# Two-layer attention and mixture-of-experts kernel: weights of later layers loaded during the first attention, expert choice moved into the main loop, 128-row spread

## The chip, the cores and the metric

The kernel runs on one core of a Trainium2 chip. The metric is the device time of one execution in microseconds (us), smaller is better. One more execution was recorded by the profiler; its span, instruction by instruction, is what the rows below come from.

## The reference, cut to what matters

`x` is 64 batches of 128 rows by 128 channels. Four sublayers are added to it one after the other. The change touches what prepares the first one, the second one, and what lies between them:

```python
x = x + L0_xattn(ctx, ctx, layernorm(x), mask, w_out, b_out)    # 16 heads of 8, 77 keys
x = x + L0_ffn(layernorm(x), router_w, correction_bias, ...)    # below
x = x + L1_xattn(ctx, layernorm(x), ...)                        # 16 heads of 64
x = x + L1_ffn(layernorm(x), w_gate, w_up, w_down)              # weights quantised by blocks of 32

# L0_ffn: 16 experts in 4 groups of 4, for every row of xf
scores = sigmoid(xf @ router_w.T); sb = scores + correction_bias
group_scores = (sum of the 2 best sb of each group)             # the best 2 groups stay
topk = (best 4 experts of the groups that stay, first index wins a tie)
w = scores[topk] / (scores[topk].sum() + 1e-20)
h = silu(xf @ gate_w[e]) * (xf @ up_w[e])                       # e over experts, 32 wide each
out = (silu(xf @ sg.T) * (xf @ su.T)) @ sd.T + sum_e w[e] * h[e] @ down_w[e]
```

## The kernel before

All of `x` stays in on-chip memory. The program is a row of blocks; a block gives each engine its own instruction stream, engines wait for each other by semaphores inside it, and all engines meet at its end. In order of time:

- **Load.** `load_and_prepare` calls `quantise_weights`. SyncE (SP) issues the three weights of the last layer, `ident`, then four quarters of `x`; ScalarE issues 16 other loads (`weights`), of which the largest are `wq`, `wk`, `wv` and `gate_up`. VectorE quantises the three weights of the last layer (7 steps each, L1479 to L1485). In a second block, which needs every load, TensorE makes 16 products of `wq` and `wk` (L207), ScalarE keeps them (L200) and rounds `wv` and `gate_up` (L196, L197), and VectorE takes row statistics of `x` (L218, four batches an iteration) and the low parts of `wv` and `gate_up`. None of these products, and neither `wv` nor `gate_up`, is read before the second sublayer.
- **Row scales.** `row_scales` turns statistics into mean and reciprocal deviation. It stands ahead of each sublayer.
- **First attention.** `attention0` runs over 64 batches. SP loads four masks at a time and one `ctx` per batch, three batches ahead.
- **Expert choice.** `route_all` has 16 groups of four batches. GpSimd normalises rows in two passes (L919, L921), TensorE transposes them (L901) and multiplies by the router (L907), ScalarE copies (L885, L886) and applies the sigmoid (L889). VectorE then chooses the experts of 16 batches at a time, in four parts: `route` (L942 to L1007) is a chain in which most steps wait for the one before.
- **Main loop of the feed-forward.** `ffn0` takes the 16 groups in software-pipelined steps (`pipelined_deep`). For j from 0 to 5 TensorE makes the gate and the up product of 128 hidden channels, each of three products of high and low halves (L48 to L50). ScalarE takes the sigmoid of the gate (L776), VectorE multiplies it with the gate (L726) and by the up product (L733). For j of 2 to 5 TensorE also spreads the expert weights over channels (L818, with 48 rows of contraction), VectorE multiplies by them (L720), and the down products of the group before follow (L827). VectorE forms the combined weights of the next group (L741), which TensorE transposes (L842).
- Then the second attention and the quantised feed-forward, which the change does not touch.

Of the kernel before, what the change touches and what calls it, by code (L numbers as in the profile page):

```python
# [28 lines left out]
ALU = mybir.AluOpType  # L29
# [133 lines left out]
def load_and_prepare(nc, dram, T, bank):  # L163

    NB = T["batches"]
    with ExitStack() as stack:
        core = Core(nc, stack)
        wq = core.sb("wq_by_dim", [64, 16, P], F32)
        wk = core.sb("wk_by_dim", [64, 16, P], F32)
        wv = core.sb("wv_raw", [P, 1024], F32)  # L170
        gu = core.sb("gate_up_raw", [P, 2, 6, P], F32)
        x_in = [core.sem(f"x_in{k}") for k in range(4)]
        w_in = core.sem("weights_in")
# [4 lines left out]
        prepared = core.sem("prepared")  # L178

        weights = [(T["headmask"], dram["headmask"]), (T["groupmask"], dram["groupmask"]),  # L180
                   (T["tri"], dram["tri"]), (T["expert_rows"], dram["expert_rows"]), (T["blockstart"], dram["blockstart"]),
                   (wq, dram["wq"].rearrange("(h d) c -> d h c", d=64)), (wk, dram["wk"].rearrange("(h d) c -> d h c", d=64)),
                   (wv, dram["wv"]), (gu, dram["gate_up"].rearrange("c (s j h) -> c s j h", s=2, j=6)),
                   (T["down"], dram["down"].rearrange("(j h) c -> h j c", h=P)), (T["router"], dram["router"]),
                   (T["w_out0"], dram["w_out0"]), (T["w_out1"], dram["w_out1"].rearrange("(j d) c -> d j c", d=P)),
                   (T["bout_row"][0:1, :], dram["b_out0"].unsqueeze(0)),
                   (T["router_bias"], dram["router_bias"].partition_broadcast(P)),
                   (T["ln_cols"], dram["ln_cols"])]
        quantise_weights(nc, dram, T, T["ffn1"], bank, x_in, weights, w_in)

        block = stack.enter_context(nc.Block())

        @block.scalar
        def _(act):
            act.wait_ge(w_in, 16 * len(weights))
            nc.scalar.copy(T["wv"][0][:, :], wv[:, :]).then_inc(wv_hi, 1)  # L196
            nc.scalar.copy(T["gate_up"][0][:, :, :, :], gu[:, :, :, :]).then_inc(gu_hi, 1)  # L197
# [3 lines left out]
            act.wait_ge(prepared, 1)  # L201

        @block.tensor
        def _(pe):
            pe.wait_ge(w_in, 16 * len(weights))
            for h in range(16):
                mm = pe.matmul(bank[h // 4][:, (h % 4) * P:(h % 4 + 1) * P], wq[:, h, :], wk[:, h, :], start=True, stop=True)  # L207
                if h % 4 == 3:
                    mm.then_inc(qk_done, 1)

        @block.vector
        def _(dve):
            def statistics(k):
# [5 lines left out]

            for k in range(3):  # L220
                statistics(k)
            dve.wait_ge(w_in, 16 * len(weights))
            nc.vector.tensor_copy(T["identb"][:, :], T["ident"][:, :])

            nc.vector.tensor_copy(T["onerow"][:, :, :], T["ident"][:, 0:16].unsqueeze(2).to_broadcast([P, 16, P]))
            nc.vector.tensor_copy(T["onerow_f"][:, :], T["ident"][:, 0:1].to_broadcast([P, P]))
            dve.wait_ge(wv_hi, 1)
            nc.vector.tensor_tensor(T["wv"][1][:, :], wv[:, :], T["wv"][0][:, :].bitcast(F32), ALU.subtract)
            dve.wait_ge(gu_hi, 1)
            nc.vector.tensor_tensor(T["gate_up"][1][:, :, :, :], gu[:, :, :, :], T["gate_up"][0][:, :, :, :].bitcast(F32),  # L230
                                    ALU.subtract).then_inc(prepared, 1)
            statistics(3)
# [64 lines left out]
def attention0(nc, dram, T, bank):  # L297
# [10 lines left out]
    with ExitStack() as stack:  # L308
# [53 lines left out]
        def _(sp):  # L362
# [13 lines left out]
            with sp.Fori(1, NB // 4) as i:  # L376
                sp.wait_ge(mask_ready, i)
                load_masks(i)
                for k in range(4):
                    load(4 * i + k, k, False)  # L380

# [269 lines left out]
def ffn0(nc, T, bank):  # L651
# [6 lines left out]
    NG = NB // 4  # L658
    with ExitStack() as stack:
        core = Core(nc, stack)  # L660
        xT_all = core.sb("f0_xT_all", [P, NG, 512], F32)
        above = core.sb("f0_weight", [P, NB, 16], F32)
        share = core.sb("f0_share", [P, NB, 1], F32)
        with ExitStack() as s:
            route_all(nc, Core(nc, s), T, bank, xT_all, above, share)

        rows_r = core.sb("f0_expert_rows_r", [48, 4, P], F32R)
# [5 lines left out]
        gate = core.sb("f0_gate_sigmoid", [P, 2, 512], F32)  # L673
        silu = core.sb("f0_silu", [P, 2, 512], F32)
        hidden = core.sb("f0_hidden", [P, 2, 6, 512], F32)

        rows_ready = core.sem("f0_expert_rows_ready")
        zeroed = core.sem("f0_zeroed")
# [9 lines left out]
        sigmoid_done = core.sem("f0_sigmoid_done")  # L688
# [6 lines left out]
        COMB, GATE, UP, SPREAD, Y = bank[0], bank[2:4], bank[4:6], (bank[1], bank[6]), bank[7]  # L695
        block = stack.enter_context(nc.Block())

        @block.gpsimd
        def _(pool):
            nc.gpsimd.memset(combine[:, :, :, :], 0.0).then_inc(zeroed, 1)  # L700

# [1316 lines left out]
```

## Time and profile before

| | |
|---|---|
| time, median of 3 runs | 2595.16 us (2591.68 to 2596.08) |
| time of the profiled execution | 2593.45 us |
| its span in the trace | 2591.7 us |
| TensorE matmul busy | 2333.9 us, 90% |
| VectorE busy | 1768.8 us, 68% |
| ScalarE busy | 1468.4 us, 57% |
| GpSimd busy | 800.0 us, 31% |

Stages in order of time follow one another without overlap, so each is read for itself. A busy share above is a mean over stages that wait for different things. "Granted clock" is the share of TensorE's full 2.4 GHz: 1.00 is 2.4 GHz and 0.50 is 1.2 GHz. Matmuls are pipelined, so the distance between two starts is the cost of the first, and its printed duration is longer than that.

### The profile page before, as it was taken

The page shows a single profiled execution, that of the slowest core. Times are in us where ns is not written, and L with a number is a line of the kernel's source. Part 1 is how long each engine was busy: PE and PEld are TensorE (multiplying, and loading weights), DVE is VectorE, ACT ScalarE, POOL GpSimd, SP SyncE. Part 2 cuts the span into 40 slices and gives each one's busy share as a digit, 9 for nine tenths or more (in the row PEclk, how much of TensorE's full clock was granted, in tenths as well). Part 3 has the DMA queues.
Part 4 walks back from the last instruction along what each step waited for, and adds up shares of the span by engine and source line. Part 5 has one row for each costly group of instructions (what it writes and reads, how often), then busy time and mean ns, then how long its engine had stood idle before and what let it go on. Part 6 is the DMA issues. An engine that isn't in the chain of part 4 may idle for free. (4 is left out here: it accounts for less than half of the span.)

```text
span 2591.7 us, 65241 instructions
## 1 busy us (share of the span) xinstructions
PE 2333.9 (90%) x20661; PEld 1964.1 (76%) x20661; DVE 1768.8 (68%) x4260; ACT 1468.4 (57%) x4173; POOL 800.0 (31%) x907
## 2 busy tenths in 40 slices
PE   1899998689997999999999999999999999988807
PEld 1677776657776888888888888888888888865407
DVE  4888887777776666666666666666666666567896
ACT  1566666322222666666666666666666666545965
POOL 0777776500000323333333333333333233250000
PEclk9999999589998999999999999999999999989958
DMA  5000000000000000000000000000000000000004
GB/s 138 19 14 15 12 14 7 0 1 0 0 0 3 6 5 5 5 5 4 4 5 5 5 5 5 5 5 5 4 4 5 5 5 4 5 0 0 0 0 130
DMA packets 54484, 29.64 MB, mean 11 GB/s; under 512 B 12529, under 2 KB 51954, under 8 KB 54434
## 3 DMA queue, kind: packets, MB, share of 16 engines
q1 hardware_dynamic: 49024, 25.02, 3.5%
q10 hardware_dynamic: 5410, 4.00, 0.7%
q8 instruction: 26, 0.43, 0.1%
q14 instruction: 24, 0.20, 0.0%
HBM read 20.61 MB, written 8.39 MB: 11 GB/s over the span
## 5 line engine op out<-in xcount | busy, mean ns | idle before, releaser
L1119 POOL TENSOR_TENSOR a_probs<-a_probs,a_rden 128x410 f32<-128x410 f32 x512 | 445.2, 870 | 991.4 <-DVE a_rden L1141 991.4
L1223 ACT ACTIVATE a_probs<-bank,a_negmax 128x205 f32<-128x205 f32 x1024 | 434.1, 431 | 430.5 <-DVE a_negmax L1135 429.2
L1176 DVE TENSOR_TENSOR a_g_lo<-bank,a_g_hi 128x512 fp32r<-128x512 f32 x256 | 177.1, 692 | 307.8 <-ACT a_g_hi L1251 246.3
L1135 DVE TENSOR_REDUCE a_negmax<-bank 128x2 f32<-128x410 f32 x512 | 297.1, 580 | 61.6 <-PE bank L50 60.4
L48 PE MATMUL bank<-a_kv_hi,a_g_hi 128*128 128x206 f32 x1024 | 303.5, 296 | 5.5 <-DVE a_g_lo L1176 2.4
L1307 PE MATMUL bank<-ident,a_probs 128*128 128x128 f32 (+1 forms) x2048 | 307.6, 272 | 0.0
L1339 PE MATMUL bank<-a_kv,wq_wk 128*128 128x128 f32 x2048 | 298.0, 289 | 0.8 <-DVE a_kv L1164 0.8
L1339 PEld LDWEIGHTS bank<-a_kv,wq_wk 128*128 128x128 f32 x2048 | 249.4, 192 | 44.3 <-issue 43.2
L50 PE MATMUL bank<-a_kv_hi,a_g_lo 128*128 128x206 f32 x1024 | 282.2, 276 | 0.0
L49 PE MATMUL bank<-a_kv_lo,a_g_hi 128*128 128x206 f32 x1024 | 282.0, 275 | 0.0
L1320 PE MATMUL bank<-a_turned_probs,a_v 128*64 128x128 f32 (+1 forms) x4096 | 281.4, 278 | 0.0
L1320 PEld LDWEIGHTS bank<-a_turned_probs,a_v 128*64 128x64 f32 (+1 forms) x4096 | 219.8, 136 | 41.0 <-issue 41.0
L48 PEld LDWEIGHTS bank<-a_kv_hi,a_g_hi 128*128 128x128 f32 x1024 | 195.8, 191 | 57.4 <-issue 43.6
L1307 PEld LDWEIGHTS bank<-ident,a_probs 128*128 128x128 f32 (+1 forms) x2048 | 226.0, 144 | 0.3 <-issue 0.2
L1147 DVE COPY a_turned_probs<-bank 128x512 f32<-128x512 f32 x320 | 218.3, 682 | 1.3 <-PE bank L1307 1.3
L1251 ACT CAST a_g_hi<-bank 128x512 fp32r<-128x512 f32 x256 | 151.8, 593 | 96.3 <-PE bank L1339 96.3
L1223 ACT ACTIVATION_READ_ACCUMULATOR a_probs<-bank,a_negmax 128x1 f32 x1024 | 204.3, 200 | 0.0
L1141 DVE RECIPROCAL a_rden<-a_den 128x2 f32<-128x2 f32 x512 | 85.0, 166 | 173.6 <-ACT a_probs L1223 171.5
L49 PEld LDWEIGHTS bank<-a_kv_lo,a_g_hi 128*128 128x128 f32 x1024 | 196.3, 192 | 5.0
L50 PEld LDWEIGHTS bank<-a_kv_hi,a_g_lo 128*128 128x128 f32 x1024 | 197.1, 192 | 0.0
L535 ACT COPY a_turned_probs<-bank 77x512 f32<-77x512 f32 x256 | 135.8, 581 | 87.7 <-PE bank L598 87.7
L776 ACT ACTIVATE f_gate_sigmoid<-bank 128x512 f32<-128x512 f32 x96 | 57.4, 597 | 198.4 <-PE bank L50 189.5
(294 smaller groups left out, 5039.1 us busy)
## 6 DMA issues: line engine op xcount, KB each, us to landing
a_ctx<-in_ctx SPq DMA_DIRECT2D x128, 38.5 KB
x_parked<-x SPq DMA_DIRECT2D x64, 64.0 KB, 1.6
x<-x_parked SPq DMA_DIRECT2D x16, 256.0 KB, 2.9
out_x<-x SPq DMA_DIRECT2D x16, 256.0 KB, 2.4
a_mask<-in_mask SPq DMA_DIRECT2D x16, 154.0 KB, 2.5
gate_up_raw<-in_gate_up ACTq DMA_DIRECT2D x1, 768.0 KB
blockstart<-in_blockstart ACTq DMA_DIRECT2D x1, 512.0 KB
wq_by_dim<-in_wq ACTq DMA_DIRECT2D x1, 512.0 KB
```

What stands on the lines that cost most here:

```text
L48: pe.matmul(out, a[0], b[0], start=start, stop=False)
L49: pe.matmul(out, a[0], b[1], start=False, stop=False)
L50: return pe.matmul(out, a[1], b[0], start=False, stop=stop)
L1119: nc.gpsimd.tensor_tensor(probs[:, s % 4, :, :], probs[:, s % 4, :, :], rden[:, 2 * s:2 * s + 2].unsqueeze(2).to_broadcast([P, 2, J]), ALU ...
L1135: nc.vector.tensor_reduce(negmax[:, 2 * s:2 * s + 2], SCORES[s % 2][:, :].rearrange("p (h j) -> p h j", h=2)[:, :, 0:J], AX.X, ALU.max, ne ...
L1147: nc.vector.tensor_copy(turnedP[:, s % 4, :, :, :], PT[s % 2][:, :].rearrange("p (k h t) -> p k h t", k=2, h=2)).then_inc(kept_by_dve, 1)
L1176: nc.vector.tensor_tensor(g_lo[:, 512 * c:512 * c + 512], GB[:, :], g_hi[:, 512 * c:512 * c + 512].bitcast(F32), ALU.subtract).then_inc(g_ ...
L1223: e = nc.scalar.activation(probs[:, s % 4, i, :], SCORES[s % 2][:, 256 * i:256 * i + J], ACT.Exp, bias=negmax[:, h:h + 1], accum_out=den[: ...
L1251: nc.scalar.copy(g_hi[:, 512 * c:512 * c + 512], GB[:, :]).then_inc(g_hi_ready, 1)
L1307: mm = pe.transpose(PT[s % 2][0:rows, (2 * k + i) * P:(2 * k + i + 1) * P], probs[:, s % 4, i, at:at + rows], T["ident"][:, :])
L1320: mm = pe.matmul(NUM[64 * e:64 * e + 64, (u % 4) * P:(u % 4 + 1) * P], v[0:rows, p, k, 2 * u + e, :], turnedP[0:rows, u % 4, k, e, :], sta ...
L1339: mm = pe.matmul(GB[:, i * P:(i + 1) * P], T["m"][:, 4 * c + i, :], kv[:, p, 0:P], start=True, stop=True)
```

## The change

`load_first` takes the place of the two load blocks. It loads only what the first attention needs (`x`, `ident`, `headmask`, the output weight and bias) and the weights of the last layer, whose quantisation stays here. The twelve other loads (`later_weights`) are issued by SP inside `attention0`, two ahead of each of the six first refills of masks and `ctx`. A new block `prepare_weights` after `attention0` does the rounding and the 16 products. `score_all` is `route_all` without the choice; its rows are normalised on VectorE, in one instruction per batch. The choice is made in `ffn0` for a pair of groups (8 batches) at a time: the first pair in one piece ahead of the loop, every later pair in eight pieces that are strewn over two steps. The gate goes through one Silu on ScalarE in place of sigmoid and multiplication, and the spread product contracts 128 rows (80 of them zero) in place of 48. Two blocks that kept their semaphores now clear them at their end.

```diff
-        quantise_weights(nc, dram, T, T["ffn1"], bank, x_in, weights, w_in)
+def prepare_weights(nc, T, bank, raw, loaded, count):
+            act.wait_ge(loaded, 16 * count)
+            nc.scalar.copy(T["gate_up"][0][:, :, :, :], raw["gu"][:, :, :, :]).then_inc(gu_hi, 1)
+            nc.scalar.copy(T["wv"][0][:, :], raw["wv"][:, :]).then_inc(wv_hi, 1)
...
+def load_first(nc, dram, T, bank):
...
+            load_x(0)
+            for k, name in enumerate(("w_gate", "w_up")):
+                sp.dma_start(raw[k][:, :, :].rearrange("p (j r) i -> p j (r i)", j=3), dram[name].rearrange("(j p) c -> p j c", p=P)).then_inc(w_in, 16)
+            sp.dma_start(raw[2][:, :, :].rearrange("p r i -> p (r i)"), dram["w_down"]).then_inc(w_in, 16)
+            load_x(1)
+            load_x(2)
+            load_x(3)
...
+            statistics(0)
+            dve.wait_ge(w_in, 48)
             for k in range(3):
+                quantise(k)
...
+            for k in range(1, 4):
                 statistics(k)
...
+            spread = 7
+            for i in range(1, spread):
+                for to, source in later[2 * i - 2:2 * i]:
+                    sp.dma_start(to[tuple(slice(None) for _ in to.shape)], source).then_inc(loaded, 16)
+                refill(i)
...
-        combT = core.sb("f0_combT", [48, 2, 512], F32R)
+        combT = core.sb("f0_combT", [P, 2, 512], F32R)
...
             def hide(b, j, p):
-                dve.wait_ge(sigmoid_done, 6 * b + j + 1)
-                wait(dve, hidden_done, 6 * b + j - 1)
-                nc.vector.tensor_tensor(silu[:, j % 2, :], GATE[j % 2][:, :], gate[:, j % 2, :], ALU.mult).then_inc(silu_done, 1)
...
             def step(late, b, n, t, p):
+                ahead, rest = t is not None and p, t is not None and not p
                 if n is not None:
+                    combine_weights(n, p)
                 if ended:
                     add(late - 1)
                 if b is not None:
                     hide(b, 0, p)
+                if ahead:
+                    best_pairs(at, base)
+                if rest:
+                    drop_groups(base)
...
+            def activate(b, j):
                 act.wait_ge(gate_done, 6 * b + j + 1)
+                wait(act, hidden_done, 6 * b + j - 1 if j else 6 * b - 1)
+                nc.scalar.activation(silu[:, j % 2, :], GATE[j % 2][:, :], ACT.Silu).then_inc(silu_done, 1)
...
-            pipelined(pool, NG, step)
+                for k in range(4):
+                    nc.vector.tensor_scalar(xn[:, 1 - p, k, :], T["x"][:, 4 * n + k, :], T["mean"][:, 4 * n + k, :], T["rstd"][:, 4 * n + k, :],
+                                            ALU.subtract, ALU.mult).then_inc(xn_ready, 1)
```

On VectorE a step of the main loop began like this before (a loop iteration; `f_silu`, `f_hidden` are the two multiplications, `f_combine` the weights for the next group, `x` the sum of the group that ended):

```order
L726 TENSOR_TENSOR f_silu<-bank,f_gate_sigmoid 128x512
L733 TENSOR_TENSOR f_hidden<-bank,f_silu 128x512
L741 TENSOR_TENSOR f_combine<-f_weight,f_share 128x4x48
...
L709 TENSOR_TENSOR x<-bank,x 128x128
...
L726 TENSOR_TENSOR f_silu<-bank,f_gate_sigmoid 128x512
L733 TENSOR_TENSOR f_hidden<-bank,f_silu 128x512
...
L750 TENSOR_TENSOR f_xT_lo<-f_xT_all,f_xT_hi 128x512
```

And like this now, in the step that finishes a pair of groups (`drop_groups` stands between the first two hidden multiplications):

```order
L925 TENSOR_TENSOR f_combine<-f_weight,f_share 128x4x48
L897 REGISTER_ALU
L899 ISA
L899 TENSOR_TENSOR x<-bank,x 128x512
L914 ISA
L918 TENSOR_TENSOR f_hidden<-bank,f_silu 128x512
...
L857 TENSOR_TENSOR f_left<-f_biased,f_second 128x128
...
L859 TENSOR_TENSOR f_left<-f_left,f_third 128x128
...
L863 MAX f_top<-f_left 128x8 x8
...
L918 TENSOR_TENSOR f_hidden<-bank,f_silu 128x512
```

The combined weights moved from behind the first hidden multiplication to the head of the step, the multiplication with the sigmoid is gone, and pieces of the choice stand in its place.

On SyncE the refill of the first attention was this loop before:

```order
L376 UNCONDITIONAL_BRANCH
L371 ISA
L371 DMA a_mask<-in_mask 128x4x77
L43 REGISTER_ALU
L368 DMA a_ctx<-in_ctx 77x128
```

Now the first six refills are written out, each behind two loads of weights (from the fourth refill's weights to the fifth's):

```order
L471 DMA down<-in_down 128x6x128
L471 DMA wq_by_dim<-in_wq 64x16x128
L457 DMA a_mask<-in_mask 128x4x77
L454 DMA a_ctx<-in_ctx 77x128 x4
L471 DMA wk_by_dim<-in_wk 64x16x128
L471 DMA wv_raw<-in_wv 128x1024
```

The weight loads stand ahead of the masks of the same refill, so those masks and `ctx` queue behind them.

## Rows read from the trace of the kernel before

**Rows 1.** Stages: stretch, length, PE, PEld, DVE, ACT, POOL busy, clock, DMA share, GB/s
```profile
63.30:451.40 388.10, 364.18 (x4736) 276.18 (x4736) 322.33 (x912) 247.69 (x705) 280.90 (x324) 0.99 0.05 13
454.90:498.30 43.40, 39.80 (x192) 39.30 (x192) 27.48 (x67) 22.04 (x49) 33.89 (x32) 0.50 0.00 0
498.30:526.70 28.40, 0.00 (x0) 0.00 (x0) 26.40 (x115) 0.00 (x0) 0.00 (x0) 0.50 0.00 0
526.70:811.70 285.00, 273.05 (x1472) 207.74 (x1472) 215.49 (x432) 74.85 (x130) 0.53 (x1) 0.99 0.00 0
547.00:802.00 255.00, 249.52 (x1361) 190.18 (x1361) 195.70 (x391) 66.23 (x117) 0.00 (x0) 1.00 0.00 0
492.59:503.86 11.27, 5.37 (x26) 5.26 (x26) 10.54 (x47) 2.55 (x7) 0.00 (x0) 0.50 0.00 1
```

**Rows 2.** Timeline of the load, from its start to the first attention (start, duration, what)
```profile
2.92 21.26 SPq L1463 DMA_DIRECT2D x<-in_x  x4
...
7.60 0.55 DVE L1479 TENSOR_REDUCE f_weight_step<-f_gate_raw 128x12 f32<-128x384 f32 x1 [7.60 <-DMA ident<-in_ident]
...
16.11 0.56 DVE L1485 TENSOR_TENSOR f_down_raw<-f_down_raw,f_weight_step 128x384 f32<-128x384 f32 x1
...
36.47 7.16 PE L207 MATMUL bank<-wk_by_dim,wq_by_dim 64*128 64x128 f32 x32 [18.85 <-PEq L1440]
...
38.12 0.98 DVE L218 BATCH_NORM_STATS2 x_stats<-x  x4 [0.26 <-issue]
...
43.67 0.60 ACT L200 ACTIVATE wq_wk<-bank 128x512 f32<-128x512 f32 x1 [1.11 <-PE bank L207]
...
56.37 3.18 DVE L218 BATCH_NORM_STATS2 x_stats<-x  x16
...
63.30 0.38 SPq L371 DMA_DIRECT2D a_mask<-in_mask  x1
```

**Rows 3.** Timeline: end of the first attention's block, next block's first instruction
```profile
450.25 0.29 DVE L480 BATCH_NORM_STATS2 x_stats<-x 128x6 f32<-128x128 f32 x1
...
451.44 1.28 ACT L294 ACT_TABLE_LOAD   x1 [2.83 <-PEq L151]
```

**Rows 4.** Timeline: the first transposes of the expert choice
```profile
457.16 1.12 PE L901 MATMUL bank<-ident,fr_xn 128*128 128x128 f32 x4 [7.27 <-POOL fr_xn L921]
```

**Rows 5.** Timeline: one instruction of the choice, in the first and second part
```profile
475.46 1.25 DVE L962 TENSOR_TENSOR fr_tie<-fr_best 128x256 f32<-128x256 f32 x1
...
494.91 0.42 DVE L962 TENSOR_TENSOR fr_tie<-fr_best 128x256 f32<-128x256 f32 x1
```

**Rows 6.** Timeline of the main loop: TensorE at a step's second and third j, VectorE beside
```profile
546.73 0.35 DVE L741 TENSOR_TENSOR f_combine<-f_weight,f_share 128x192 f32<-128x192 f32 x1
...
650.38 0.40 PE L50 MATMUL bank<-f_xT_hi,gate_up_lo 128*128 128x512 f32 x1
...
650.76 0.35 DVE L741 TENSOR_TENSOR f_combine<-f_weight,f_share 128x192 f32 x1
...
651.16 0.65 PE L842 MATMUL bank<-ident,f_combine 128*128 128x128 f32 x4 [0.39 <-DVE f_combine L741]
...
651.82 0.68 DVE L726 TENSOR_TENSOR f_silu<-bank,f_gate_sigmoid 128x512 f32<-128x512 f32 x1
...
652.59 0.39 PE L49 MATMUL bank<-f_xT_lo,gate_up_hi 128*128 128x512 f32 x1
652.82 0.40 PE L50 MATMUL bank<-f_xT_hi,gate_up_lo 128*128 128x512 f32 x1
653.15 0.49 PE L818 MATMUL bank<-f_combT,f_expert_rows_r 48*128 48x512 f32 x1
653.57 1.60 PE L827 MATMUL bank<-down,f_hidden 128*128 128x128 f32 x12
```

**Rows 7.** Timeline of SyncE in the first attention: two refills
```profile
94.80 17.99 SPq L368 DMA_DIRECT2D a_ctx<-in_ctx  x4
115.71 0.40 SPq L371 DMA_DIRECT2D a_mask<-in_mask  x1
```

More of the change, by code:

```diff
@@ L200, in _ @@
                 nc.scalar.activation(T["m"][:, 4 * k:4 * k + 4, :], bank[k][:, :].rearrange("p (h c) -> p h c", h=4), ACT.Copy, scale=64 ** -0.5).then_inc(qk_kept, 1)
-            act.wait_ge(prepared, 1)
         @block.tensor
         def _(pe):
-            pe.wait_ge(w_in, 16 * len(weights))
+            pe.wait_ge(loaded, 16 * count)
             for h in range(16):
-                mm = pe.matmul(bank[h // 4][:, (h % 4) * P:(h % 4 + 1) * P], wq[:, h, :], wk[:, h, :], start=True, stop=True)
+                mm = pe.matmul(bank[h // 4][:, (h % 4) * P:(h % 4 + 1) * P], raw["wq"][:, h, :], raw["wk"][:, h, :], start=True, stop=True)
                 if h % 4 == 3:
@@ new lines, in _ @@
+            for k in range(1, 4):
+                statistics(k)
+        @block.tensor
+        def _(pe):
+            for k in range(3):
+                pe.wait_ge(chain, 7 * k + 7)
+                for j in range(3):
+                    mm = pe.transpose(bank[k][:, j * P:(j + 1) * P], raw[k][:, 4 * j:4 * j + 4, :].rearrange("p r i -> p (r i)"), T["ident"][:, :])
+                mm.then_inc(turn_done, 1)
+        @block.gpsimd
+        def _(pool):
+            nc.gpsimd.memset(T["bout_row"][:, :], 0.0).then_inc(zeroed, 1)
@@ new lines, in _ @@
+        @block.scalar
+        def _(act):
+            act.dma_start(T["ident"][:, :], dram["ident"]).then_inc(ident_in, 16)
+            act.dma_start(T["headmask"][:, :], dram["headmask"]).then_inc(first_in, 16)
+            act.wait_ge(zeroed, 1)
+            act.dma_start(T["bout_row"][0:1, :], dram["b_out0"].unsqueeze(0)).then_inc(first_in, 16)
+            for k in range(2):
+                act.wait_ge(turn_done, k + 1)
+                nc.scalar.copy(turned[:, k, :, :], bank[k][:, 0:384].rearrange("p (j c) -> p j c", j=3)).then_inc(kept, 1)
+                act.wait_ge(kept, k + 1)
+                nc.scalar.copy(W["gu"][0][:, k, :, :], turned[:, k, :, :]).then_inc(hi_ready, 1)
+            act.wait_ge(turn_done, 3)
+            nc.scalar.copy(W["down"][:, :, :], bank[2][:, 0:384].rearrange("p (j c) -> p j c", j=3))
+            act.wait_ge(first_in, 32)
@@ L294, in _, with attention0 @@
                     nc.scalar.activation(root[0:p, :], var[0:p, :], ACT.Sqrt).then_inc(rooted, 1)
-def attention0(nc, dram, T, bank):
+def attention0(nc, dram, T, bank, later, loaded):
     NB = T["batches"]
@@ L375, in _, with refill @@
                 load(k, k, True)
-            with sp.Fori(1, NB // 4) as i:
+            def refill(i):
                 sp.wait_ge(mask_ready, i)
@@ L380, in _ @@
                     load(4 * i + k, k, False)
+            spread = 7
[3 more added lines that the diff above has]
+                refill(i)
+            with sp.Fori(spread, NB // 4) as i:
+                refill(i)
         @block.gpsimd
@@ L909, in _ @@
             pipelined(pe, NG, step)
-        @block.gpsimd
-        def _(pool):
+        @block.vector
+        def _(dve):
             def step(b, n, p):
```

489 lines of the change are left out of this document (236 added, 253 removed).

## The prediction

> **What bounds the kernel now.** I read the busy time and granted clock by stage first, then the timeline at each border of a stage the change touches, and the waits by timeline inside the loop. The stages run one after the other, so a stage's own limit is the kernel's. The reader should see four different limits [rows 1, 2]. (a) The first attention begins at 63.30 us, behind loads that it mostly does not need, 16 products, and statistics that VectorE begins only at about 37 us. (b) The first attention itself, 388.1 us, has TensorE busy for 364.2 us. (c) The expert choice takes 43.4 us in which TensorE is busy for 39.8 us at a granted clock of 0.50 (1.2 GHz), and then 28.4 us in which only VectorE works. (d) The main loop, 285.0 us, is TensorE's: 249.5 of 255.0 us in its middle, where VectorE has 195.7 us and ScalarE 66.2 us. The loop's period is (650.76 - 546.73) / 6 = 17.34 us per group [rows 6].
>
> **The change part by part.**
>
> *Load.* VectorE's chain now decides. The first quarter of `x` is first on SP's queue. Four quarters were issued in 21.3 us beside as many bytes of the other queue [rows 2]; a quarter alone I put at landing by 8 us (bounds 6 and 12). Then: a quarter's statistics are 4 iterations of four instructions at about 1.2 us (0.98 busy and 0.22 idle), 4.8 us; quantising is the 9.1 us from 7.60 to 16.67; two subtractions of the size of L1485, 1.2 us; the other 12 iterations, 14.4 us. That ends at 37.5 us. From the last statistics to the start of the attention was 63.30 - 59.55 = 3.75 us. So the attention starts at 41.3 us in place of 63.30: **-22.0 us**. Bounds: sixteen statistics ran in 3.18 us once (0.8 per four), which would make it 6.4 us earlier; a landing at 12 us makes it 4 us later. The other quarters arrive in time even at the rate of before, since the last is wanted at about 33 us.
>
> *First attention.* The twelve loads lie on SP ahead of six refills. They hold up what stands behind them, masks and `ctx`. SP has slack: four `ctx` issues are spread over 18 us by waits for buffers, the next mask goes out 3 us after the last of them, and a `ctx` is fetched three batches ahead [rows 7]. A batch takes 388.1 / 64 = 6.1 us, so there are some 18 us of cover for some 1 MB, which at the 4 MB in 21.3 us of [rows 2] is 5 us. **0**; without that cover, 5 us at each of the four refills with large weights.
>
> *Weight preparation.* The work of 36.44 to 44.27 us, TensorE's 7.16 us and the last copy, moves to where nothing lies beside it [rows 2]. TensorE enters cold, as it did there. With a block's border of 0.5 us: **+8.3 us** (between 4.3, if the products ran at double clock, and 9).
>
> *Normalisation on VectorE.* Four instructions of 128 columns, nearest to the 0.98 us of four statistics, replace two GpSimd passes. TensorE is busy for 39.8 of 43.4 us, so only the start gains: the transposes at 457.16 come at about 456. **-1.0 us** (0 to -2.2) [rows 1, 2, 4]. TensorE's instructions there are the same, so I keep the clock of 0.50.
>
> *Tail of the choice.* The 28.4 us are gone [rows 1]. In their place: a block end with clearing of semaphores, 451.44 - 450.54 = 0.9 us [rows 3], and the choice of the first pair, alone on VectorE. A part for 16 batches took 11.27 us [rows 1]. For 8 batches 8 of the maxima go (0.08 us each, 0.7), 15 instructions of 256 columns at 0.42 us become 128 columns (the one of 192 is 0.35, so about 0.28: -2.1) [rows 5, 6], and small ones lose 0.4: 8.1 us. Zero fills before it and the combination and first pieces behind it bring the first product to about 11.0 us after the block's start, where it was 3.2. **-28.4 + 0.9 + 7.8 = -19.7 us.** Bounds for a pair: 5.6 us (half of a part) and 11.3 (a whole).
>
> *Spread over 128 rows.* Ordinary products start 0.23 us apart. The spread product starts 0.33 us behind the product before it (653.15 - 652.82) and is followed after 0.42 us, though all of them stream 512 columns [rows 6]. What distinguishes it is its 48 rows. At 0.23 us for both distances, 0.10 + 0.19 = 0.28 us are saved, 64 times: **-17.9 us**. Bounds: 0, if the distances come from something else, and 0.28.
>
> The Trainium skill says under "Why this matters for your kernels" of "TensorE: Matmul & The Clock Gate" that one matmul with a short contraction takes the same time as a full one; by that alone the spread would give nothing and the sum would be 17.9 us higher. "TensorEngine Tiling (Array Packing)", "Key Properties", says that a change of tiling mode drains the engine. The trace shows both distances longer, which fits the second; no run here has the 128 rows yet.
>
> *Place of the combination.* TensorE comes free for the transposes at about 650.61 and starts them at 651.16, since `f_combine` stands behind the first hidden multiplication [rows 6]. Now it is at the step's head: about 0.55 us in each of 14 steps, **-7.7 us** (0 to -7.7).
>
> *Choice inside the loop, Silu.* VectorE loses 6 multiplications of 0.69 us a group and gains half a pair's choice, 4.05 us. Its 195.7 / 255 x 17.34 = 13.3 us per group stays at 13.2, with steps of about 12.4 and 14.0 since the later pieces are longer. TensorE's period becomes 17.34 - 4 x 0.28 - 0.55 = 15.7 us. The longest run of inserted work, 1.6 us between the first and second hidden product, delays the second to about 2.5 us after the first is due; TensorE next needs that bank about 5 us after. So **0** in the steady loop, and **+1.4 us** in the first group, where no down products give VectorE time. ScalarE's six activations keep their size. GpSimd is idle there, so the choice isn't stretched as in [rows 5]. Without TensorE's cover the pieces cost their 4.05 us a group. The last border now clears semaphores: **+0.4 us**.
>
> **Sum.** -22.0 + 8.3 - 1.0 - 19.7 - 17.9 - 7.7 + 1.4 + 0.4 = -58.2 us. The profiled execution took 2593.45 us, 1.7 below the median of 2595.16. 2593.45 - 58.2 = **2535 us**.
>
> **Rivals.**
>
> *The rows of the spread make no difference.* The chance is that the longer distances belong to the change between products with rounded and with plain fp32 operands, which stands behind the spread. Against it: the first distance, 0.33, lies between two rounded products, and the transposes' fp32 follows at the ordinary distance where it does not wait. 2535 + 18 = 2553 us. Chance 0.20.
>
> *VectorE becomes the loop's bound.* If the small dependent steps cost twice what they do alone, as where GpSimd worked beside them (1.25 against 0.42 us, [rows 5]), a group is 9.2 + 8.1 = 17.3 us and the loop stays as it was: the last two savings are lost, 2535 + 25.6 = 2561 us. Chance 0.07.
>
> *Slower than before.* The same mechanism, if pieces and waits hold back the hidden products so far that a group takes more than 17.34 + (58.2 - 25.6) / 16 = 19.4 us. The pair's choice would have to cost 20 us in place of 8.1, so 2.5 times; even beside GpSimd a part took about twice its time. From there each further us per group adds 16: 21 us gives 2593 + 26 = 2619. Chance 0.02.
>
> *The weights stop the first attention, so their move is no gain.* If the cover is smaller than I read it, four refills lose 5 us each: 2555 us. Chance 0.05.
>
> **How the numbers follow.** The likeliest case has 0.66 and its own range is 2525 to 2547 (faster statistics and warm products to late landing and a longer first pair). The other cases reach from 2553 up. To leave out no more than 2 in 10 the range is 2524 to 2560. This kernel's three runs lie within 0.2% of each other, so 0.2%, 5 us, is what can be told from no change. Faster: all cases but the slow one and a piece of the loop-bound one, 0.96; within 0.2%: 0.01; slower: 0.03.
>
> **What would show it.** The first attention's first mask at 41 us; its length at 388; a block of 8 us with the 16 products behind it; transposes starting about 1 us after the choice's block, clock 0.50; no stretch of 28 us, but 11 us before the first product; spread products 0.23 us apart from both neighbours; no wait of L842's successor for `f_combine`; a period of 15.7 us. A period over 16.5 us, or waits of TensorE for `f_hidden` in the steady loop, would make the prediction wrong, as would spread distances that stay at 0.33 and 0.42.

## The result, and the profile after

The changed kernel takes 2524.32 us (median of 4 runs, 2521.42 to 2525.01) where the kernel before took 2594.80 (4 runs beside them, 2591.68 to 2596.08): ratio 0.9728, 95% interval 0.9711 to 0.9745. Its profiled execution took 2521.42 us with a span of 2519.6, against 2593.45 and 2591.7 before: the span is 72.1 us shorter, where 58.2 were forecast. The profiled execution is the fastest of the four (the others took 2523.88 to 2525.01); the medians differ by 70.5. The measured 2524 lies at the low edge of the range of 2524 to 2560, and just outside the likeliest case's own 2525 to 2547. So the direction and the places are as forecast, and the sum is 14 us short of this profile's difference, 12 of the medians'.

The stretches of the changed kernel that answer to those of before (columns as in [rows 1]):

```profile
40.90:428.60 387.70, 363.38 (x4736) 275.43 (x4737) 322.16 (x912) 247.49 (x706) 280.96 (x324) 1.00 0.09 23
428.60:434.80 6.20, 5.23 (x32) 4.96 (x32) 2.90 (x2) 4.63 (x7) 0.00 (x0) 0.67 0.01 3
438.20:479.50 41.30, 39.73 (x192) 39.27 (x192) 17.77 (x64) 21.99 (x49) 0.00 (x0) 0.50 0.00 0
479.50:491.00 11.50, 1.04 (x4) 0.71 (x4) 8.77 (x43) 2.42 (x3) 1.14 (x3) 0.50 0.00 1
507.00:735.00 228.00, 226.83 (x1394) 199.86 (x1393) 181.23 (x503) 66.72 (x117) 0.00 (x0) 1.00 0.00 0
```

The 28.4 us in which only VectorE worked are gone, and 11.5 us stand in their place. The preparation of the weights is a stretch of its own behind the first attention. In the loop TensorE is busy 99.5% of the time.

The timeline of the changed kernel's load, VectorE and SyncE, which answers to [rows 2]:

```profile
7.78 1.04 DVE L267 BATCH_NORM_STATS2 x_stats<-x  x4 [4.76 <-DMA x<-in_x]
...
12.39 0.54 DVE L272 TENSOR_REDUCE f_weight_step<-f_gate_raw 128x12 f32<-128x384 f32 x1
...
21.48 1.02 DVE L289 TENSOR_TENSOR f_gate_up_lo<-f_weight_turned,f_gate_up_hi 128x384 fp32r<-128x384 f32 x2
22.42 2.77 DVE L267 BATCH_NORM_STATS2 x_stats<-x  x12
...
40.91 0.39 SPq L457 DMA_DIRECT2D a_mask<-in_mask  x1
```

VectorE has work from 7.78 us on, and the first attention's mask is issued at 40.91 in place of 63.30.

The timeline of TensorE and VectorE at the end of the score stage and in the loop of the changed kernel, which answers to [rows 4] and [rows 6]:

```profile
439.46 2.14 PE L1114 MATMUL bank<-ident,fr_xn 128*128 128x128 f32 x8 [5.60 <-DVE fr_xn L1132]
...
481.33 0.29 DVE L820 TENSOR_TENSOR f_biased<-f_score,router_bias 128x128 f32<-128x128 f32 x1 [9.11 <-POOL f_score L807]
...
489.45 0.36 DVE L925 TENSOR_TENSOR f_combine<-f_weight,f_share 128x192 f32<-128x192 f32 x1
...
491.06 0.79 PE L48 MATMUL bank<-f_xT_hi,gate_up_hi 128*128 128x512 f32 x1
...
642.95 0.39 PE L50 MATMUL bank<-f_xT_hi,gate_up_lo 128*128 128x512 f32 x1
643.18 0.60 PE L1066 MATMUL bank<-ident,f_combine 128*128 128x128 f32 x4
...
644.78 0.39 PE L50 MATMUL bank<-f_xT_hi,gate_up_lo 128*128 128x512 f32 x1
645.01 0.39 PE L1042 MATMUL bank<-f_combT,f_expert_rows_r 128*128 128x512 f32 x1
645.24 1.50 PE L1051 MATMUL bank<-down,f_hidden 128*128 128x128 f32 x12
646.50 0.48 PE L48 MATMUL bank<-f_xT_hi,gate_up_hi 128*128 128x512 f32 x1
```

The first pair's choice takes 481.33 to 489.45, 8.1 us, as forecast. The transposes of the combination follow the product before them at the ordinary 0.23 us, so their wait is gone. The spread has 0.23 us to either side, and the down products behind it take 646.50 - 645.24 = 1.26 us where they took 1.36 with 48 rows (e1 shows it). A group's period is 15.10 us (17.34 before, 15.7 forecast).

### The profile page after: what moved, and what is told of

Same layout as the page of the kernel before. It is cut to its first block and busy times, and to the rows that moved or that the text cites. A ratio compares the mean times of both kernels' runs of the same rounds, so it can differ in the third digit from the quotient of the medians.

```text
span 2519.6 us, 65288 instructions
## 1 busy us (share of the span) xinstructions
PE 2304.2 (91%) x20661; PEld 1967.9 (78%) x20661; DVE 1719.8 (68%) x4309; ACT 1469.0 (58%) x4173; POOL 766.7 (30%) x877
## 5 line engine op out<-in xcount | busy, mean ns | idle before, releaser
L1255 DVE TENSOR_REDUCE a_negmax<-bank 128x2 f32<-128x410 f32 x512 | 296.8, 580 | 64.6 <-PE bank L50 64.0
L1427 PE MATMUL bank<-ident,a_probs 128*128 128x128 f32 (+1 forms) x2048 | 307.7, 272 | 0.0
L509 POOL TENSOR_TENSOR a_probs<-a_probs,a_rden 128x616 f32<-128x616 f32 x128 | 154.6, 1226 | 40.5 <-DVE a_rden L566 40.4
```

What stands on the lines that cost most here:

```text
L509: nc.gpsimd.tensor_tensor(probs[:, p, h, :], probs[:, p, h, :], rden[:, h].unsqueeze(2).to_broadcast([P, 8, S]), ALU.mult).then_inc(scaled, 1)
L1255: nc.vector.tensor_reduce(negmax[:, 2 * s:2 * s + 2], SCORES[s % 2][:, :].rearrange("p (h j) -> p h j", h=2)[:, :, 0:J], AX.X, ALU.max, ne ...
L1427: mm = pe.transpose(PT[s % 2][0:rows, (2 * k + i) * P:(2 * k + i + 1) * P], probs[:, s % 4, i, at:at + rows], T["ident"][:, :])
```

## The experiments

A span below is that of the profiled execution. Executions differ by some us even where the code is the same, and most of that lies in two places. The block of weight preparation took 6.2 us in the changed kernel's profile, 6.7 in e8 and 8.1 in the six others that have it behind the first attention; the last feed-forward took 325 to 328 us. Both go with the moment at which the granted clock changes (see the last section). The first attention itself took between 387.7 and 388.3 us in all but two profiles (386.9 in e4, 389.4 in e10). So I also give **the middle**: the time from the first instruction of the block behind the attention and the weight preparation (row scales) to its like behind the expert layer. It is 360.5 us in the kernel before and 305.2 in the changed one.

**e1, e2, e3: the spread with 48, 64 and 96 rows in the changed kernel.** One line differs, the number of rows:

```diff
-pe.matmul(SPREAD[j % 2][:, :], rows_r[:, j - 2, :], combT[:, p, :], start=True, stop=True).then_inc(spread_done, 1)
+pe.matmul(SPREAD[j % 2][:, :], rows_r[0:48, j - 2, :], combT[0:48, p, :], start=True, stop=True).then_inc(spread_done, 1)
```

> The changed kernel with the spread product contracting 48 rows again, nothing else undone. Changed kernel's span 2519.6 us. Row-mode theory: a product of fewer rows than a full mode costs a gap before it, a gap behind it, and about 0.1 us in the down products that follow, 0.40 us per spread in all, 64 spreads: span 2519.6 + 25 = about 2545. Prediction's term as it stood (0.28 us): 2537.5. Rival, rows make no difference and the gaps were another edit's: 2519.6, and starts 0.23 us apart.

> The changed kernel with a spread product of 64 rows (16 of them zero). If it is the array's mode that matters (64 rows is a mode of its own, next below 128), the whole cost of 48 rows is there: span about 2545, starts 0.33 and 0.42 us apart. If the cost comes with rows left empty in a mode, a full mode of 64 has none: 2520.

> The changed kernel with a spread product of 96 rows. Mode theory: 96 rows need the full mode, no cost: span 2520, starts 0.23 us apart. Rival, any product of fewer than 128 rows pays, or pays in proportion to the rows missing: 2526 to 2545.

Measured: 48 rows 2548.86 us (2547.19 to 2550.09; ratio to before 0.9828, 0.9811 to 0.9844); 64 rows 2548.22 (0.9829, 0.9812 to 0.9845); 96 rows 2526.23 (0.9743, 0.9727 to 0.9759). The middle is 328.9, 329.2 and 305.4 us. TensorE in the loop with 48 rows:

```profile
644.84 0.40 PE L50 MATMUL bank<-f_xT_hi,gate_up_lo 128*128 128x512 f32 x1
645.17 0.49 PE L1042 MATMUL bank<-f_combT,f_expert_rows_r 48*128 48x512 f32 x1
645.59 1.60 PE L1051 MATMUL bank<-down,f_hidden 128*128 128x128 f32 x12
646.95 0.48 PE L48 MATMUL bank<-f_xT_hi,gate_up_hi 128*128 128x512 f32 x1
```

and with 96 rows:

```profile
646.97 0.39 PE L50 MATMUL bank<-f_xT_hi,gate_up_lo 128*128 128x512 f32 x1
647.20 0.40 PE L1042 MATMUL bank<-f_combT,f_expert_rows_r 96*128 96x512 f32 x1
647.44 1.50 PE L1051 MATMUL bank<-down,f_hidden 128*128 128x128 f32 x12
648.70 0.48 PE L48 MATMUL bank<-f_xT_hi,gate_up_hi 128*128 128x512 f32 x1
```

From the product ahead of the spread to the product behind the down block it is 2.11 us with 48 rows, 1.73 with 96 and 1.72 with 128. The cost is a step between 64 and 96 rows, not a slope, and is 0.39 us a time: 0.10 ahead of the spread, 0.19 behind it, 0.10 more inside the down block. The period with 48 or 64 rows is 16.67 us, so (16.67 - 15.10) / 4 = 0.39.

The Trainium skill says under "Key Properties" of "TensorEngine Tiling (Array Packing)" that a change of the tiling mode drains TensorE. These traces agree with a drain on the way in and on the way out, and show that 96 rows do not count as a change. They show the time, not what the engine does in it.

**e4: the kernel before, with the 128-row spread alone.**

```diff
-rows_r = core.sb("f0_expert_rows_r", [48, 4, P], F32R)
-combT = core.sb("f0_combT", [48, 2, 512], F32R)
+rows_r = core.sb("f0_expert_rows_r", [P, 4, P], F32R)
+combT = core.sb("f0_combT", [P, 2, 512], F32R)
+nc.gpsimd.memset(rows_r[:, :, :].bitcast(F32), 0.0).then_inc(zeroed, 1)
-nc.scalar.copy(combT[:, q, :], COMB[0:48, :]).then_inc(comb_hi_ready, 1)
+nc.scalar.copy(combT[:, q, :], COMB[:, :]).then_inc(comb_hi_ready, 1)
```

> The kernel before with that one edit, the spread of 128 rows. Before's span 2591.7 us. Mode theory: 60 to 64 spreads by 0.40 us, TensorE being the bound there: 2566 to 2568, a ratio of 0.990. Prediction's term: 2574. Rival, another engine takes over as bound at once: 2585 or more.

Measured: 2569.88 us, ratio 0.9911 (0.9895 to 0.9928), span 2566.3, so -25.4 us. That this is 64 x 0.40 is in part luck: 1.6 us of it lie ahead of the first attention and 1.3 in it, where the code is that of before. The middle goes from 360.5 to 338.2 us, -22.3. In a steady group the price is that of the changed kernel, (17.34 - 15.76) / 4 = 0.39 us a time; the first group, which waits for VectorE, gives only 0.3 us. So alone the edit is worth 22.3 of the 23.7 us that it is worth in the changed kernel (e1). TensorE in this kernel's loop:

```profile
637.24 0.40 PE L50 MATMUL bank<-f_xT_hi,gate_up_lo 128*128 128x512 f32 x1
638.03 0.66 PE L844 MATMUL bank<-ident,f_combine 128*128 128x128 f32 x4 [0.39 <-DVE f_combine L742]
```

The wait for the combination stays: 0.79 us between the two in place of 0.23, 0.56 too much (0.65 in every second group), in groups of 15.76 us on average.

**e5: the combination behind the first hidden product again, in the changed kernel.**

```diff
-                if n is not None:
-                    combine_weights(n, p)
                 ended = late
...
                 if b is not None:
                     hide(b, 0, p)
+                if n is not None:
+                    combine_weights(n, p)
```

The sum of the group that ended, which stood behind the combination in the kernel before, now stands ahead of it.

> The changed kernel (span 2519.6 us in its profile) with one edit: each group's combination weights are again computed behind the first hidden product of the next expert instead of before it. The prediction's term: TensorE waits again some 0.55 us in each of 14 groups, so +7.7 us, span 2527 to 2528, with gaps of about 0.5 us ahead of the spread of the first expert in a group. Rival: the wait was owed to the order of before as a whole, with the choice drawn out over every group, and the place of the combination alone does not matter here: span 2519 to 2521.

Measured: 2528.14 us, 0.9746 (0.973 to 0.9762), span 2526.4; the middle is 307.7 us, +2.6. The span falls near the term's forecast by chance: of its surplus of 6.8 us, 1.9 lie in the weight preparation and 2.4 behind the expert layer. The weight preparation in e5, whole, and in the changed kernel, cut where its clock falls (columns as in [rows 1]):

```profile
428.51:436.62 8.11, 7.16 (x32) 6.87 (x32) 2.90 (x3) 4.72 (x7) 0.00 (x0) 0.50 0.01 2
```

```profile
428.60:430.70 2.10, 2.07 (x18) 2.10 (x19) 0.52 (x1) 2.10 (x2) 0.00 (x0) 1.00 0.04 8
430.70:434.80 4.10, 3.16 (x16) 2.86 (x14) 2.37 (x2) 2.53 (x6) 0.00 (x0) 0.51 0.00 0
```

The code is the same. In e5 the granted clock had fallen to 0.50 before the 16 products, in the changed kernel it fell 2.1 us behind their start. The waits of TensorE in e5's loop, 507 to 735 us (total, times, longest):

```profile
PE bank L1066 <- DVE f_combine L925: 1.4, 7, 0.4
```

Only every second group waits. Its transposes start 0.57 us behind the product ahead of them, 0.34 too much; the other groups lose less than 0.1. So the place of the combination is worth 2.6 us here, not 7.7, and neither theory had it: the wait of 0.56 us in every group needs the order of before **and** the VectorE work of before.

**e6: no choice in the loop.** The kernel leaves out the choice of every pair of groups but the first.

```diff
-ahead, rest = t is not None and p, t is not None and not p
+ahead, rest = False, False
```

> The changed kernel without the pieces of the choice in the main loop: the experts of the second and later pairs of groups are not chosen, so the output is not the reference's; all products remain, the weights are those of whatever stands in memory. Prediction's step: VectorE has slack in a steady group (13.2 of 15.1 us), so the loop keeps its period of 15.1 us, and at most the first group gains: span 2517 to 2520. Rival: VectorE is a second bound in the loop, by its waits on f_hidden and the spread's banks, and its 1.7 us less per group give TensorE back 0.3 to 0.8 us per group: span 2508 to 2515.

Measured: 2523.07 us, 0.9728 (0.9712 to 0.9744), span 2520.3. The loop:

```profile
507.00:735.00 228.00, 226.83 (x1393) 199.92 (x1392) 139.64 (x266) 67.14 (x117) 0.00 (x0) 1.00 0.00 0
```

VectorE has 139.6 us of work instead of 181.2, and TensorE's 226.83 us do not move: the period stays at 15.10. In a steady group the choice costs nothing. In the first group it costs 11.24 - 10.26 = 1.0 us, from its transposes to the next group's; the middle is 1.7 us shorter.

**e7: Sigmoid and a product on VectorE in place of Silu.**

```diff
-nc.scalar.activation(silu[:, j % 2, :], GATE[j % 2][:, :], ACT.Silu).then_inc(silu_done, 1)
+nc.scalar.activation(gate[:, j % 2, :], GATE[j % 2][:, :], ACT.Sigmoid).then_inc(sigmoid_done, 1)
...
+nc.vector.tensor_tensor(silu[:, j % 2, :], GATE[j % 2][:, :], gate[:, j % 2, :], ALU.mult).then_inc(silu_done, 1)
```

> The changed kernel with ScalarE's Silu taken apart again into Sigmoid on ScalarE and a product with the gate on VectorE, six more instructions of 0.69 us per group. VectorE would then have 13.2 + 4.1 = 17.3 us of work per group against TensorE's 15.1. Theory: VectorE becomes the bound of the main loop: 15 groups x (17.3 - 15.1) = +33 us, span 2545 to 2556, TensorE waiting on f_hidden or on the spread's banks. Rival: what moved to ScalarE was hidden beside TensorE in either kernel, Silu is worth nothing: span 2519 to 2522.

Measured: 2554.56 us, 0.9852 (0.9835 to 0.9868), span 2552.0; the middle is 334.7 us, +29.6. TensorE now waits in the steady loop (546 to 734 us; PEld is its weight load):

```profile
PEld bank L1047 <- DVE f_hidden L912: 14.0, 16, 1.1
PEld bank L48 <- DVE f_silu L918: 8.6, 11, 0.8
...
PE bank L48 <- DVE f_silu L918: 6.0, 11, 0.5
PEld bank L1071 <- DVE f_combine L930: 3.9, 12, 0.4
```

VectorE is busy 181.64 of 187.91 us there. The groups take 16.5 and 17.8 us in turn, 17.15 on average, of which VectorE is busy for 16.6; so it is the bound, with a little less work than the 17.3 us that I had expected. The early combination is still nearly in time: the transposes start 0.12 us late, in every second group. The first group takes 15.2 us. So Silu is what makes room for the choice: without it the loop would be VectorE's, and the loop's other gains would be lost.

**e8: the rows normalised on GpSimd again** (two passes over a group in place of four instructions on VectorE).

```diff
-nc.vector.tensor_scalar(xn[:, 1 - p, k, :], T["x"][:, 4 * n + k, :], T["mean"][:, 4 * n + k, :], T["rstd"][:, 4 * n + k, :],
-                        ALU.subtract, ALU.mult).then_inc(xn_ready, 1)
+nc.gpsimd.tensor_tensor(xn[:, 1 - p, :, :], T["x"][:, rows, :], T["mean"][:, rows, :].to_broadcast(wide), ALU.subtract).then_inc(xn_ready, 1)
+nc.gpsimd.tensor_tensor(xn[:, 1 - p, :, :], xn[:, 1 - p, :, :], T["rstd"][:, rows, :].to_broadcast(wide), ALU.mult).then_inc(xn_ready, 1)
```

> The changed kernel with the rows of the score stage normalised on GpSimd again in two passes over a whole group, in place of four VectorE instructions. The prediction charged 1.0 us for the earlier start; the trace of the changed kernel shows its first score 2.1 us earlier in the stage than the kernel before. Theory: all of these 2.1 us come from the normalisation: span 2521.5 to 2522, the first transposes of the stage at some 2 us later after its start. Rival: GpSimd's passes also slow VectorE's copies in the stage, so the period of 2.45 us per group grows: up to +6 us, span 2526. Other rival: the start is set by something else, no change.

Measured: 2525.91 us, 0.974 (0.9724 to 0.9757), span 2522.6; the middle is 307.4 us, +2.2. Its first transposes:

```profile
441.09 1.11 PE L1114 MATMUL bank<-ident,fr_xn 128*128 128x128 f32 x4 [6.63 <-POOL fr_xn L1134]
443.21 1.12 PE L1114 MATMUL bank<-ident,fr_xn 128*128 128x128 f32 x4 [1.00 <-POOL fr_xn L1134]
```

They stand 5.69 us behind the row scales' first instruction, 1.03 later than in the changed kernel, and the second group's wait 1.00 us more. The stage is 2.1 us longer by these two starts alone.

**e9 and e10: the twelve loads early again, with their work ahead of the attention.** In e9 the loads are issued on ScalarE's queue, in e10 on SyncE's behind the rows of `x`; in both the rounding and the 16 products stand between `load_first` and the attention.

```diff
+for to, source in later:
+    act.dma_start(to[tuple(slice(None) for _ in to.shape)], source).then_inc(loaded, 16)
...
-attention0(nc, dram, T, bank, later, loaded)
-prepare_weights(nc, T, bank, raw, loaded, len(later))
+load_first(nc, dram, T, bank, later, loaded)
+prepare_weights(nc, T, bank, raw, loaded, len(later))
+row_scales(nc, "rows0", [x_rows + (False,)])
+attention0(nc, dram, T, bank, [], loaded)
```

> The changed kernel with the twelve loads of later weights issued again in the first loads, on the ACT queue beside the rows of x, and their rounding and products ahead of the first attention. Theory of the prediction: the 22 us at the start came from their bytes sharing the DMA engines with x and from the work that stood behind them, so the first mask is issued at about 63 us again while the block behind the attention (6.2 us) is gone: span 2519.6 + 22.4 - 6.2 = 2536. Rival: the block costs the same wherever it stands and x lands as early: span 2519 to 2521.

> As the run with the weights loaded early, but their loads are issued on SP's queue behind the last rows of x. Theory: what counts is whether bytes of the weights go ahead of x's rows; with x first the statistics run as in the changed kernel, and the weights land while VectorE works, so only the 6.2 us of rounding and products stand before the attention in place of behind it, at a lower clock perhaps: span 2520 to 2525. Rival: the loads compete with x all the same and the work of ScalarE waits behind them: span 2530 to 2538.

Measured: e9 2534.97 us, 0.9774 (0.976 to 0.9789), span 2529.9; e10 2526.68, 0.9734 (0.9719 to 0.9749), span 2525.1. The first mask is issued at 57.53 and 49.03 us. e9's timeline, ScalarE (the queue and the engine), TensorE, VectorE:

```profile
7.87 1.04 DVE L267 BATCH_NORM_STATS2 x_stats<-x  x4 [4.93 <-DMA x<-in_x]
...
15.52 0.90 PE L298 MATMUL bank<-ident,f_gate_raw 128*128 128x128 f32 x3 [15.52 <-DVE f_gate_raw L278]
...
20.75 5.93 ACTq L312 DMA_DIRECT2D ln_cols<-in_ln_cols  x1
26.71 1.28 ACT L315 ACT_TABLE_LOAD   x1 [26.71 <-issue]
28.01 0.48 ACT L315 COPY f_weight_turned<-bank 128x384 f32<-128x384 f32 x1
...
29.14 0.56 DVE L289 TENSOR_TENSOR f_gate_up_lo<-f_weight_turned,f_gate_up_hi 128x384 fp32r<-128x384 f32 x1 [7.62 <-ACT f_gate_up_hi L317]
```

My theory for e9 was half wrong. The weights' bytes do not hold back the first quarter of `x`, which is there at 7.87 us, as in the changed kernel (7.78); issuing the other three takes 12.65 us in place of 7.42, and VectorE waits for none of them. What costs is the issuing. ScalarE is occupied by its loads until 26.7 us, the turned weights wait for it since 15.5, and VectorE stands 7.6 us behind it. With the loads on SyncE, where only the load of `w_out` is queued behind them, that is gone (e10 - e9 = -8.5 us at the mask), and what is left of e10 is the block of rounding and products, 8.1 us ahead of the attention, which is also what it takes behind it in most profiles. So where the block stands makes no difference that these runs show: e10's median is 2.4 us above the changed kernel's, and one of its four runs took 2521.42 us, as little as the changed kernel's fastest.

**e11 and e12: a kernel without the preparation block.** The 16 products and their copies go to the start of the expert layer, under the first pair's choice; the rounding goes into the score stage: in e11 all of it on GpSimd from the start, in e12 on GpSimd once the last rows are normalised, with the low parts on VectorE.

```diff
-prepare_weights(nc, T, bank, raw, loaded, len(later))
...
+pool.wait_ge(loaded, 16 * count)
+pool.wait_ge(xn_ready, 4 * NG)
+nc.gpsimd.tensor_copy(T["gate_up"][0][:, :, :, :], raw["gu"][:, :, :, :]).then_inc(rounded, 1)
+nc.gpsimd.tensor_copy(T["wv"][0][:, :], raw["wv"][:, :]).then_inc(rounded, 1)
...
+for h in range(16):
+    mm = pe.matmul(bank[4 + h // 4][:, (h % 4) * P:(h % 4 + 1) * P], raw["wq"][:, h, :], raw["wk"][:, h, :], start=True, stop=True)
```

> The changed kernel without the block of weight preparation: the weights are rounded on GpSimd under the score stage, and the sixteen products with their four copies stand on TensorE and ScalarE at the start of the expert layer, where both engines wait some 8 to 11 us for VectorE's choice of the first pair. Theory: the block's 6.2 us and a border vanish, span 2512 to 2514. Rival one: the first pair's choice is not what TensorE waits for, and the products delay it by up to 5 us: span 2517 to 2519. Rival two: GpSimd's passes slow VectorE's copies in the score stage, and the stage is longer by up to 6 us: span 2518 to 2520.

> As the run with the products under the first choice, but GpSimd rounds only once the last rows of the score stage are normalised (7.2 us before the stage's end in the changed kernel), and VectorE takes the low parts behind it. In the run before, eight normalisations of VectorE took 9.32 us beside GpSimd's four passes over the weights, in place of 2.14 us. Theory: that overlap alone ate the gain; without it the first transposes of the stage stand 6.2 us earlier than in the changed kernel and the lead stays to the end: span 2513 to 2514, median 2517 to 2519. Rival: the products on TensorE ahead of the first pair's combination hold it back by 1 us or more of their own, or the first group runs at a lower clock for longer: span 2515 to 2518.

Measured: e11 2525.33 us (5 runs, 2525.05 to 2525.80), 0.9736 (0.9723 to 0.975), span 2523.3, no gain. Rival two had the mechanism: the stage is 7.2 us longer. e11's groups from 432 to 441 us (busy us, mean ns):

```profile
L1152 DVE TENSOR_SCALAR fr_xn<-x,x_mean,x_rstd 128x128 f32<-128x128 f32 x7 | 9.1, 1363 | 0.5 <-PEq L326 0.5
L1106 POOL TENSOR_TENSOR gate_up_lo<-gate_up_raw,gate_up_hi 128x1536 fp32r<-128x1536 f32 x1 | 3.4, 3418 | 0.1
L1107 POOL TENSOR_TENSOR wv_lo<-wv_raw,wv_hi 128x1024 fp32r<-128x1024 f32 x1 | 2.3, 2342 | 0.0
```

Eight normalisations that take 2.14 us alone took 9.32 us beside GpSimd's passes, which ended at 440.40; TensorE's first transposes followed at 440.53, later than in the changed kernel (439.46) although the stage began 6.1 us earlier. The Trainium skill says under "Who interferes with whom" of "SBUF — State Buffer" that VectorE and GpSimd share a pair of ports, that `tensor_scalar` can be a form that takes it, and that the one that comes second waits for the whole instruction of the other. The trace agrees. The first four normalisations took 1.52, 1.06, 3.58 and 2.38 us, and each ended 0.08 us behind one of GpSimd's four passes of 1.46, 1.04, 3.42 and 2.34 us; the four behind them took 0.34 us each.

e12 took 2516.43 us (5 runs, 2516.22 to 2518.27), ratio 0.9703 (0.969 to 0.9716), the fastest kernel here, 7.9 us below the changed one, with no overlap of their runs. Its timeline, VectorE, GpSimd, TensorE:

```profile
432.20 2.14 DVE L1150 TENSOR_SCALAR fr_xn<-x,x_mean,x_rstd 128x128 f32<-128x128 f32 x8 [0.53 <-PEq L326]
...
466.26 1.46 POOL L1104 CAST gate_up_hi<-gate_up_raw 128x1536 fp32r<-128x1536 f32 x1 [46.06 <-DVE fr_xn L1150]
...
474.10 7.16 PE L1033 MATMUL bank<-wk_by_dim,wq_by_dim 64*128 64x128 f32 x32 [1.00 <-PEq L151]
483.87 1.09 PE L1076 MATMUL bank<-ident,f_combine 128*128 128x128 f32 x4 [2.61 <-DVE f_combine L927]
```

The middle is 305.0 us with everything of the removed block inside it, and the block is gone: 6.1 us against the changed kernel's profile, 8.1 against the block's length in most profiles, which is near the 7.9 between the medians. The products end 2.6 us before the combination comes, so the rival (products hold it back) falls. The profiled span of 2516.5 is above the forecast 2513 to 2514, the median just below 2517 to 2519: the part of the span behind the expert layer was 3.1 us longer in this profile than in the changed kernel's. 2.9 of it lie in the last feed-forward, whose code is the same and whose granted clock over its first 114 us is 0.87 here and 0.90 there.

## Why the prediction was right, and where its sum was off

Each term against the profiles (us):

| step of the prediction | forecast | measured |
|---|---|---|
| load, up to the first mask | -22.0 | -22.4 |
| first attention | 0 | -0.4 |
| weight preparation | +8.3 | +6.1 (+8.1 in six of eight profiles) |
| tail of the choice, border, first product | -19.7 | -20.1 |
| normalisation on VectorE | -1.0 | -2.1 |
| spread over 128 rows | -17.9 | -23.7 (e1; alone, e4: -22.3) |
| combination's wait | -7.7 | -7.7 (14 waits, 0.55 and 0.64 us in turn, less at both ends) |
| first group, the choice's pieces and Silu | +1.4 | -0.6 |
| last border and rest | +0.4 | -1.2 |

The first-group row: from the first gate product to the third set of transposes it took 17.2 us before, 16.6 in e1 and 16.2 in the changed kernel; the step from e1 is the spread's, which leaves -0.6. The clock rises in this stretch, and e2, whose spread costs what e1's does, took 17.0 there, so some tenths of it are scatter. The last row is +0.3 for the border, -0.8 at the loop's end, which no experiment takes apart, and -0.7 in the transposes, which take 0.41 us to the next product behind a wait and 0.36 without one. The rows add up to the span's difference.

**Right.** The load: the statistics are VectorE's chain, and the quarter of `x` landed in time. The first attention took in the twelve loads for nothing; the traffic in it rose from 13 to 23 GB/s and its length did not move. The tail, down to the 8.1 us for a pair. The loop stayed TensorE's (e6): over two steady groups of 30.20 us VectorE was busy 25.36, 12.7 a group where 13.2 were forecast. The pieces of the choice were 3.2 us of that and not 4.05 (e6), and one edit had no term: the sum of a group is now one instruction of 0.69 us in place of four of 0.28.

**The step that failed is the size of the spread's term.** I read two surpluses, 0.10 and 0.19 us, and took 0.28 (they add up to 0.29). A third, 0.10 us in the down block behind it, was in [rows 6] (1.60 us for twelve products) and could not be told from ordinary there, since no down block of that trace stood behind a 128-row product. I had then called 0.28 the upper bound, which no row supported. That is 6 us of the 14. The rival that the rows make no difference, and with it the sum by the Trainium skill's rule on short contractions ("Why this matters for your kernels" of "TensorE: Matmul & The Clock Gate"), is refuted for this loop by e1, e3 and e4: the rule is about a product by itself, and among full ones a 48-row product costs 0.39 us, of which its own record shows 0.10 (0.49 against 0.39 us). The rival's cause, the change from rounded to plain fp32 operands, falls with it, since that change is still there at 128 rows.

**Weight preparation** looks 2.1 us too dear, and that is chance. In the changed kernel's profile the clock fell 2.1 us behind the start of the products (0.67 on the mean of the stretch), which took 5.23 us, and 1.6 us behind it in e8, 5.73 us. In e1, e2, e3, e5, e6 and e7 it had fallen before them, and they took 7.16 us and the block 8.1, as forecast. The three other executions of the changed kernel were 2.5 to 3.6 us longer than the profiled one; no profile of them tells whether this block is why.

**Normalisation** gave 2.1 and not 1.0: I counted the first group's start and left out that the second group waits 1.00 us for GpSimd too (e8).

**The first group** lost nothing. The pieces do cost 1.0 us in it (e6), about as forecast, and Silu saves more: one VectorE instruction fewer in front of each hidden product, in the group where VectorE is late anyway (15.2 us without it, e7). My term left Silu out of that group.

**The combination's term was right in size and wrong in its cause.** I had put it down to the place alone. With the old place only 2.6 us come back (e5); with the new place and the old multiplication the waits for the combination add up to 1.4 us (e7, in a loop that is VectorE's). So either edit by itself leaves little of the wait, and the two share the term. How they would divide it in the kernel before is not shown, since neither was made there alone; and that the multiplication counts because it stood ahead of the combination is argued from the order of the instructions. Of the period's 2.24 us, 4 x 0.39 are the spread's, 0.60 the wait and 0.05 the transposes behind it.

## What to carry to other kernels

Measure what an odd-shaped product costs by the distance from its predecessor to the first product that is ordinary again, several instructions on, rather than by its own record. When work moves onto an engine with slack, ask what leaves that engine in the same change: here six multiplications made room for half a pair's choice, and without them the gain in the loop was gone. A load costs its issuing engine time even where its bytes delay nothing; issue it where nothing urgent is queued behind. And before a difference of 2 or 3 us is given a cause, compare the same block in every profile that has the same code: here two blocks changed length with the clock alone.

## What the runs showed of the hardware that I had not expected

- The cost of a short contraction among full ones is a step: 0.39 us at 48 and at 64 rows, 0 at 96 (periods 16.67, 16.67, 15.15; 15.10 us at 128).
- Four passes of GpSimd over 128x1024 to 128x1536 stretched eight small VectorE instructions from 2.14 to 9.32 us, one of the small ones to the length of each pass (e11). The low parts took 3.42 and 2.34 us on GpSimd, beside VectorE's waiting instructions, against 1.76 and 1.22 on VectorE alone.
- The moment at which the granted clock falls behind the first attention lay between 3.1 us before and 2.1 us behind the start of the 16 products, in kernels with the same code there (e1, e7: before; the changed kernel: behind). Their block took 8.1 us in the first case and 6.2 in the second. The last feed-forward took 325.1 us in the changed kernel, whose granted clock over its first 114 us is 0.90, and 327.4 us in e5 and 328.0 in e12, where it is 0.87.
- e10's 16 products took 7.17 us while the clock's column reads 1.00 (37.4 to 45.5 us), but that is no reading of the clock: the trace's first record of it is at 64.6 us, and the column prints 1.00 where there is none. At a recorded 0.50 the products took 7.16 us (e5, e12).
